# The last row tile of a graph-attention kernel: natural key order and TensorE transposes instead of moved quadrants

**Profiler page.** One profiled execution on the slowest core, in us unless ns is written; L12 is line 12 of the kernel. 1 busy time (PEld: TensorE's weight loads), 2 busy tenths in 40 slices (PEclk: granted clock), 3 DMA queues, 4 the chain that ended last, 5 costly groups with the idle time before them and its releaser, 6 DMA issues.

```text
span 457.4 us, 7977 instructions
## 1 busy us (share of the span) xinstructions
PE 430.6 (94%) x2212; PEld 361.5 (79%) x2212; DVE 343.6 (75%) x639; ACT 207.6 (45%) x494; POOL 248.0 (54%) x250
## 2 busy tenths in 40 slices
PE   6989989999999999998998989999999999999674
PEld 6878868888888888887887868788887888888564
DVE  2625698878787878788543578998999999999943
ACT  3623445545454545445423355444444444444420
POOL 2101055656565656554531015877777777777773
PEclk8999999999999999999999999999999999999977
DMA  8400677667666666666300275757666666666411
GB/s 280 180 0 6 195 202 201 186 175 201 189 180 188 182 188 179 190 183 180 120 1 0 62 205 175 197 169 206 186 201 188 201 184 201 189 201 191 109 46 35
DMA packets 34165, 72.64 MB, mean 159 GB/s; under 512 B 9056, under 2 KB 13152, under 8 KB 30048
## 3 DMA queue, kind: packets, MB, share of 16 engines
q1 hardware_dynamic: 28000, 63.99, 46.7%
q10 hardware_dynamic: 6144, 8.40, 7.4%
HBM read 36.70 MB, written 2.10 MB: 85 GB/s over the span
## 4 chain that ended last, share of the span: by engine, by line
PE 63%; DVE 16%; POOL 7%; issue 5%; ACT 3%; ACTq 2%; DMA 1%; DVEq 0%; POOLq 0%; SPq 0%
PE pv L789 17%; PE pv L788 9%; PE scores L764 8%; PE scores L762 8%; PE scores L763 8%; DVE probs L510 6%; DVE bank_max L495 4%; POOL probsT_lo L251 4%; ACTq L384 2%; PE scores L743 2%; POOL pv_lo L256 2%; PE scores L745 2%; PE scores L744 2%; DVE wh L482 1%; DMA x_all<-in_x_dram 1%
## 5 line engine op out<-in xcount | busy, mean ns | idle before, releaser
L251 POOL TENSOR_TENSOR probsT_lo<-probsT,probsT_hi 128x512 fp32r<-128x512 f32 x128 | 168.1, 1339 | 3.1 <-ACT probsT_hi L363 3.1
L789 PE MATMUL pv<-wh,probsT_hi 128*128 128x512 f32 x465 | 166.6, 400 | 0.0
L788 PE MATMUL pv<-wh,probsT_lo 128*128 128x256 f32 x465 | 131.7, 283 | 0.7 <-POOL probsT_lo L251 0.5
L371 ACT ACTIVATE probs<-scores,neg_max 128x512 f32<-128x512 f32 x128 | 86.6, 690 | 100.4 <-DVE neg_max L500 100.4
L246 POOL TENSOR_TENSOR yT_lo<-yT,yT_hi 128x256 fp32r<-128x256 f32 x32 | 23.6, 738 | 160.5 <-ACT yT_hi L344 160.5
L510 DVE TENSOR_TENSOR probs<-probs,adj_sb 128x512 f32<-128x512 f32 x128 | 96.4, 801 | 18.1 <-ACT probs L371 17.8
L789 PEld LDWEIGHTS pv<-wh,probsT_hi 128*128 128x128 f32 x465 | 88.1, 190 | 19.4
L762 PE MATMUL scores<-keys_hi,yT_hi 128*128 128x512 f32 x256 | 102.6, 401 | 0.0
L764 PE MATMUL scores<-keys_hi,yT_lo 128*128 128x512 f32 x256 | 102.6, 401 | 0.0
L763 PE MATMUL scores<-keys_lo,yT_hi 128*128 128x512 f32 x256 | 102.4, 400 | 0.0
L495 DVE TENSOR_REDUCE bank_max<-scores 128x1 f32<-128x512 f32 x128 | 83.6, 681 | 13.7 <-PE scores L764 13.5
(11 more groups left out here) (73 smaller groups left out, 397.0 us busy)
## 6 DMA issues: line engine op xcount, KB each, us to landing
adj_sb<-in_adj_dram SPq DMA_DIRECT2D x32, 1024.0 KB, 5.3
moved<-probs SPq DMA_DIRECT2D x384, 64.0 KB, 2.0
moved<-probs ACTq DMA_DIRECT2D x128, 64.0 KB, 2.2
out_dram<-normed SPq DMA_DIRECT2D x16, 128.0 KB, 4.9
moved<-in_L_gnn_W_stack_dram SPq DMA_DIRECT2D x2, 512.0 KB, 6.7
x_all<-in_x_dram SPq DMA_DIRECT2D x2, 512.0 KB, 6.6
x_all<-in_x_dram SPq DMA_DIRECT2D x1, 768.0 KB, 8.7
x_all<-in_x_dram SPq DMA_DIRECT2D x1, 256.0 KB, 3.0
```

What stands on the lines that cost most here:

```text
L251: nc.gpsimd.tensor_tensor(probsT_lo[:, j, :], probsT[:, j, :], probsT_hi[:, j, :].bitcast(F32), ALU.subtract).then_inc(probsT_split, 1)
L371: nc.scalar.activation(probs[:, c * BANK:(c + 1) * BANK], scores[:, c, :], ACT.Exp, bias=neg_max[:, b:b + 1], accum_out=bank_sum[:, b, c:c ...
L788: nc.tensor.matmul(pv[:, b, 0:D], lo, wh[:, m, 0:D], start=False, stop=False)
L789: mm = nc.tensor.matmul(pv[:, b, :], hi, wh[:, m, :], start=False, stop=final)
```

**Starting point.**

| what | value |
|---|---|
| device time, median of three | 459.0 us |
| time of the profiled execution | 459.21 us |
| its span | 457.4 us |
| TensorE (PE) busy, share of the span | 430.6 us, 94% |
| VectorE (DVE), ScalarE (ACT), GpSimd (POOL) busy | 343.6, 207.6, 248.0 us |
| a rounding of one bank, ACT L363, mean | 618 ns |
| a split of one bank, POOL L251, mean | 1339 ns |
| a subtraction of 128x512 with PSUM as source, DVE L476, median | 684 ns |
| a 128x128 transpose, PE L708, median | 272 ns |
| `weigh` of tile T-3, first start to last start, PE | 423.83 to 429.22 us |
| `weigh` of tile T-2, first start to the wait it releases (ACT L352) | 433.86 to 441.24 us |
| `weigh` of tile T-1, first start to the wait it releases (DVE L565) | 443.89 to 451.40 us |
| last normalisation, DVE L558, start | 454.81 us |

**Task.**

```python
def _gat_layer(x, W, adj):
    proj = x @ W
    Wh, Ws = jnp.split(proj, 2, axis=-1)
    scores = Wh @ Ws.T
    a = jax.nn.softmax(scores, axis=-1) * adj
    out = a @ Wh
    out = out + x
    return jax.nn.leaky_relu(out, NEG_SLOPE)      # NEG_SLOPE = 0.01

y = x
for l in range(2):
    y = _gat_layer(y, W_stack[l], adj)
return _layernorm(x + y, axis=-1)                 # eps = 1e-05
```

**Patch.** The last tile of the second layer (`LAST`, tile T-1) is treated apart. It is scored with its keys in natural order and masked with the adjacency in natural order; its quadrants aren't moved. After `weigh` of tile T-3, TensorE transposes its 16 blocks of 128x128 from `probs` into the four score banks. ScalarE rounds them from there to `probsT_hi`, and VectorE instead of GpSimd makes `probsT_lo`. The ends of the lists of GpSimd, ScalarE and VectorE are put in a new order. The diff, cut:

```diff
+        LAST = L * T - 1
+
+        def natural(l, s):
+            return isinstance(s, int) and l * T + s == LAST
@@ sync
                 for s in range(T - 2, T):
-                    move_quadrants(l, s, s % 2)
+                    if not natural(l, s):
+                        move_quadrants(l, s, s % 2)
@@ gpsimd
                 step(l, T - 1, 1, split_next=False)
-                step(l, T, 0, split_next=False)
-                step(l, T + 1, 1, split_next=False)
                 if l < L - 1:
+                    step(l, T, 0, split_next=False)
+                    step(l, T + 1, 1, split_next=False)
                     add_x(l, T - 1, 1)
                 else:
+                    split_probsT(l, T - 2, 0)
+                    split_probsT(l, T - 2, 1)
+                    add_x(l, T - 3, 1)
+                    split_probsT(l, T - 2, 2)
+                    split_probsT(l, T - 2, 3)
+                    add_resid(T - 3, 1)
+                    inverse_std(T - 3, 1)
+                    add_x(l, T - 2, 0)
+                    add_resid(T - 2, 0)
+                    inverse_std(T - 2, 0)
                     inverse_std(T - 1, 1)
@@ scalar
+            def round_last(j):
+                act.wait_ge(last_transposed, j + 1)
+                act.wait_ge(probsT_used, C * (LAST - 1) + j + 1)
+                nc.scalar.copy(probsT_hi[:, j, :], scores[:, j, :]).then_inc(last_hi_ready, 1)
...
                     exponentials(l, s, b)
-                    move_last_quadrants(l, s, b)
+                    if not natural(l, s):
+                        move_last_quadrants(l, s, b)
...
                     step(l, T - 1, 1, split_next=False)
-                    step(l, T, 0, split_next=False, scoring=False)
-                    step(l, T + 1, 1, split_next=False, scoring=False)
+                    for j in range(C):
+                        round_probsT(l, T - 2, j)
+                    scale_pv_lo(l, T - 3, 1)
+                    for j in range(C):
+                        round_last(j)
+                    scale_pv_lo(l, T - 2, 0)
@@ vector
+                    if natural(l, s):
+                        allowed = adj_sb[:, b, c * BANK:(c + 1) * BANK].rearrange("p (m r) -> p m r", r=BLK)
...
+            def rest_of_last(j):
+                dve.wait_ge(last_hi_ready, j + 1)
+                nc.vector.tensor_tensor(probsT_lo[:, j, :], scores[:, j, :], probsT_hi[:, j, :].bitcast(F32),
+                                        ALU.subtract).then_inc(last_split, 1)
...
                     step(l, T, 0, scoring=False)
-                    step(l, T + 1, 1, scoring=False)
+                    invert_sum(l, T - 1, 1)
+                    for j in range(C):
+                        rest_of_last(j)
+                    add_values(l, T - 2, 0)
+                    leaky_relu(l, T - 2, 0)
+                    statistics(T - 2, 0)
+                    dve.wait_ge(stats_ready, T - 1)
+                    normalise(T - 3, 1)
+                    aggregate(0)
                     last_tile()
                     statistics(T - 1, 1)
                     dve.wait_ge(stats_ready, T)
+                    aggregate(1)
                     normalise(T - 2, 0)
-                    aggregate(1)
                     normalise(T - 1, 1)
@@ tensor
+                        if natural(l, s):
+                            hi, lo = (a[:, k, c * BANK:(c + 1) * BANK] for a in (keys_hi, keys_lo))
...
+            def transpose_last():
+                for j in range(C):
+                    pe.wait_ge(masked, C * LAST + j + 1)
+                    for i in range(JB):
+                        m = j * JB + i
+                        mm = nc.tensor.transpose(scores[:, j, i * P:(i + 1) * P], probs[:, m * P:(m + 1) * P],
+                                                 ident[:])
+                    mm.then_inc(last_transposed, 1)
...
-                    pe.wait_ge(probsT_split, C * g + j + 1)
+                    if whole:
+                        pe.wait_ge(probsT_split, C * g + j + 1)
+                    else:
+                        pe.wait_ge(last_split, j + 1)
...
                     weigh(l, T - 3, 1)
+                    transpose_last()
                     weigh(l, T - 2, 0)
                     weigh(l, T - 1, 1)
```

More of the change, by code:

```diff
@@ L125, in gat_resnorm_kernel @@
         probsT_used = sem("probsT_used")
+        last_transposed = sem("last_transposed")
+        last_hi_ready = sem("last_hi_ready")
+        last_split = sem("last_split")
         pv_lo_ready = sem("pv_lo_ready")
@@ L759, in score @@
                     for k in range(K):
-                        hi, lo = keys_of_bank(keys_hi, k, c), keys_of_bank(keys_lo, k, c)
+                        if natural(l, s):
+                            hi, lo = (a[:, k, c * BANK:(c + 1) * BANK] for a in (keys_hi, keys_lo))
+                        else:
+                            hi, lo = keys_of_bank(keys_hi, k, c), keys_of_bank(keys_lo, k, c)
                         dst = scores[:, c, :]
@@ L772, in weigh @@
                     pe.wait_ge(pv_sum_ready, g - 1)
-                whole = not (isinstance(t, int) and g == L * T - 1)
+                whole = not natural(l, t)
                 for j in range(C):
-                    pe.wait_ge(probsT_split, C * g + j + 1)
+                    if whole:
+                        pe.wait_ge(probsT_split, C * g + j + 1)
+                    else:
+                        pe.wait_ge(last_split, j + 1)
                     for i in range(JB):
```

**Predicted.** TensorE bounds most of the run, but the change acts in its two pauses at the end, spent waiting for VectorE, ScalarE and GpSimd. Gains sum to 3.8 to 5.5 us, taken as 4.7: 454.3 us, range 452.4 to 456.6.

**After the run.** Faster: a run takes 1.1% less time than it did.

The changed kernel takes 453.95 us, the median of four runs (452.85 to 455.28), against 458.85 us for the kernel before, run beside it (four runs, 457.75 to 460.3). The ratio is 0.9886, with a 95% interval from 0.9855 to 0.9916: 1.1% faster, about 5.2 us. The spans of the profiled executions differ by the same amount: 457.4 and 452.1 us.

A forecast was written before the change was run, and what follows sets the result against it.

The forecast's parts named there:

- The start of T-2: First pause of TensorE after T-3: weighing of T-2 starts near 433.1 us and, paced by the splits, ends at 439 to 440.4.
- GpSimd's first split of T-2: GpSimd in the first pause: without ScalarE's four moves and with the addition behind two splits, ends near 432.7 instead of 433.7.
- The start of T-1: Second pause of TensorE: weighing of T-1 can start at 440.4 us instead of 443.9, a gain of 3.5.
- the residual of T-3: Ahead of T-1, VectorE waits for it: GpSimd's four splits and two additions end near 438.1 us.
- VectorE's part: After GpSimd ends near 438.1 us: statistics, normalisation and sums until 439.6, then subtractions at 0.68 us.
- The clock: Weighing of T-1: 48 matmuls take 5.8 us at full clock against 7.5, ending at 446.2; with a clock fall near 448.
- The transposes: TensorE in the first pause: sixteen at 0.27 us or less, following the masks, end by 433.3 us.
- The tail: End of the run: aggregating before the normalisation of T-2 saves 0.35 us.
- the sum of 4.7: Total gain taken from 3.8 to 5.5 us, with the second pause at most 1.5 us and the transposes filling the first.
- the full-clock case: Weighing of T-1 at full clock: 48 matmuls in 5.8 us, ending at 446.2 us.

**Why the prediction was right, and where it was not.**

The prediction was 454.3 us, range 452.4 to 456.6, with a gain of 3.8 to 5.5 us at the end of the run. Measured were 453.95 against 458.85 us, ratio 0.9886 (0.9855 to 0.9916); in the spans of the two profiled executions the gain is 5.3 us.

**The main cause.** At the end of the run TensorE waited for the transposed weights of the last two tiles, T-2 and T-1, before it could weigh them (multiply them by the values). The change takes the DMA moves and VectorE's transposes out of the last tile's chain and puts 16 TensorE transposes into a pause that TensorE had anyway. Counted from the last matmul of T-3, the last tile's weighing starts at 10.85 instead of 14.67 us and takes 6.03 instead of 7.51 us; with 0.24 us in the tail behind it that is 5.54 us. With the new transposes but the engines' lists in the old order the trace still shows 4.04 of the 5.54 us (by the times 1.2 to 3.9); with the new order and no new transposes it shows 2.46, or an estimated 3.4 without a late read of the last result that only that kernel has; and with nothing but filler matmuls in TensorE's pauses of the kernel before it shows 2.1 us. So by the traces, one execution of each, the transposes in the pause carry most of the gain, the order adds about 1.5 us to it, and the clock is a part of what the transposes bring.

**The start of T-2** was put near 433.1, and measured at 433.18 us. The prediction gave two reasons why GpSimd's first split of T-2 (the rest that the rounding leaves) ends earlier: ScalarE has no moves of the last tile to issue, and GpSimd's addition for T-3 stands behind two splits. Only the first is needed. With the addition and its scaling put back in front, T-2 started 3.67 us after T-3's last matmul, against 3.70: ScalarE and GpSimd are idle at that moment, waiting for VectorE. The order helps only while the moves are there: with them kept and the order new, T-2 started at 4.09, against 4.64 before. The step to the time was loose as well. The split was put at 432.7 and ended near 433.0 (two took from 431.76 to 434.28), and 433.1 does not follow from 432.7.

**The start of T-1** was put at 440.4 and came at 440.33 us, by the steps foretold: GpSimd's last addition ahead of it, the residual of T-3, ended at 438.35 (foretold 438.1), VectorE then did statistics, normalisation and sums until 439.5 (439.6), and one subtraction later TensorE started. That both starts came within 0.1 us is partly luck: this execution reached T-3's last matmul at 429.48 us, 0.26 later than the one the forecast was read from. Counted from that matmul, T-2 was foretold at 3.88 and came at 3.70, T-1 at 11.18 and came at 10.85; VectorE's part took 1.2 us instead of 1.5, its normalisation 0.41 us where it had taken 0.89 before. That this chain is what holds T-1 was shown by the run with the addition for T-3 back in front: the pause of 0.95 us ahead of T-1 vanished and the tile started 0.78 us earlier. The reordering that was taken for a help to T-2 therefore costs T-1 0.8 us in the trace. The part of the reordering that does help is another: ScalarE's roundings of T-1 ahead of its scaling of T-2. With that also put back, so that the whole order was the old one, the start of T-1 went from 10.07 to 12.11 us.

**The clock** was left open: T-1 ending at 446.2 with a full clock or near 448 with a fall. It was full (1.00 in both weighings), and T-1's result was read at 446.36. The two weighings became 1.14 and 1.48 us shorter. That the transposes' place in the pause matters was shown by moving them behind T-2: the pause was then empty for 3.30 us, the granted clock read 0.50 in the next 4 us (the level of 1.2 GHz), T-2 took 8.15 us instead of 6.2 and the whole gain fell to 2.44 us in the trace. The Trainium skill (TensorE: Matmul & The Clock Gate, Part 4: PE-mode transpose) states that TensorE transposes do not count as busy for the clock in the way matmuls do. The traces here do not bear that out for keeping the clock: from the start of T-3's last matmul to the start of T-2's first it is 3.70 us in both kernels, and with 1.91 us of transposes in it the clock stayed at 1.00.

**Sizes that were off.** The transposes were given up to 0.27 us each, 4.3 in all, which from 429.4 would be 433.7 and not the 433.3 that was written; they took 1.91, since they overlap, and ended at 431.6, which changed nothing, as the split of T-2 came later. The tail was to save 0.35 and saved 0.24 us. With the sum of 4.7 taken for the likeliest case, the full-clock case at the upper end of 5.5 is what came: 5.3 us in the spans, 4.9 in the medians.

**What to carry to other kernels.**

When a pipeline drains, find the engine that stands still and the chain that it waits for, and count from the row that ends each wait: that gave the start of both tiles here within 0.35 us, counted from the last matmul before the stage. Work of the waiting engine that replaces a longer chain of other engines pays twice, once by the shorter chain and once by the clock that it keeps, but only if it stands in the pause; the same transposes behind the weighing of the last tile but one brought less than half in the trace (2.44 of 5.54 us).

Before moving an operation back to clear the way, look whether its engine is idle at that point: here, with the moves gone, the addition for T-3 was free where it stood, and in its new place it held up the last tile by 0.8 us through another engine's list.

**What the runs showed of the hardware.**

Sixteen 128x128 transposes of fp32 on TensorE took 1.91 us in a row, 0.12 us each, though the record of one shows 0.27 us.

Transposes also seem to raise the clock. The changed kernel begins with nothing but transposes on TensorE; these are the first twelve and the eight that follow four others (ns: least, median, most; then us):

```profile
L854 PE MATMUL tp<-ident x12: 421/421/476, 1.5 to 3.9; 128*128 128x128 f32 x12
L726 PE MATMUL pv<-ident,moved x8: 272/272/328, 5.0 to 5.8; 128*128 128x128 f32 x8
```

The profile marks no low clock there, so that it is the clock is inferred from the pace: where the granted clock read 0.50 (the kernel with the transposes behind T-2), the record of a 128x256 matmul was likewise 0.41 us instead of 0.28.

The granted clock after a pause of TensorE in these profiles: idle for 4.25, 3.69, 3.30 and 2.69 us it fell, in one case (3.30) already before the next matmul, in others after some matmuls at full speed; idle for 1.86, 1.56, 1.46 and 0.95 us it stayed at 1.00, also right behind the transposes. Kept full by filler matmuls alone it was worth 2.1 us for two pauses, about 1 us for each weighing; TensorE then waited once in each weighing for a split of GpSimd (0.25 and 0.18 us).
